# First-half expert results: scattered by token from SBUF instead of gathered from DRAM

## The diff under test

The rows scattered to the experts in the first half are 144 floats instead of 128: behind the 128 values stand 15 marks (2 for the expert chosen third, 1 for the one chosen second, 0 otherwise) and the token's place. From these DVE computes for each loaded block of the first half the place of each of its rows in a DRAM tensor ordered by token (`target`; padding rows get a place out of bounds). A result block of the first half is copied within SBUF (`held`), GpSimd scatters it by token in two indirect DMAs (`send_result`, 64 in all), and SP loads each of the first four groups back with one plain DMA. The row numbers (`back_rows`) and gathers are computed for the second half alone. The last scatters of rows no longer wait for `xs_lo_ready`. DVE combines the first groups later.

```diff
+    AMONG = 2
+    EXT = E + 1
+    ROW = D + EXT
+    NOWHERE = 1 << 20
+    BACK_ROWS = GB * K * P
...
+    zd = nc.dram_tensor("outs_by_token", [HALF * BACK_ROWS, D], F32)
... SP, load_rows
                 if u >= NX:
                     sp.wait_ge(turned, u - NX + 1)
+                    sp.wait_ge(targeted, min(u - NX + 1, NB))
... SP, store_rows
+                if half == 0:
+                    if u == 0:
+                        sp.wait_ge(st_done, B * HG)
+                    sp.dma_start(held[u], y_rows[u % NY]).then_inc(rows_out[u % NY], 16)
+                    return
... SP, after the last store_rows
+            sp.wait_ge(results_out, NB * BC * 16)
+            for j in range(HALF):
+                sp.dma_start(back[j], zd[j * BACK_ROWS:(j + 1) * BACK_ROWS, :].rearrange("(p m) d -> p m d", p=P)).then_inc(back_in[j], 16)
... GpSimd
+            def send_result(n):
+                u, c = divmod(n, BC)
+                if c == 0:
+                    pool.wait_ge(rows_out[u % NY], 16 * (u // NY + 1))
+                    pool.wait_ge(targeted, u + 1)
+                nc.gpsimd.indirect_dma_start(zd[:, :], bass.IndirectOffsetOnAxis(ap=place_of[:, u, c:c + 1], axis=0), held[u][:, c, :], None,
+                                             bounds_check=HALF * BACK_ROWS - 1, oob_is_err=False).then_inc(results_out, 16)
...
             later = [(NG - 3, m) for m in range(1, GB * K)] + [(r, m) for r in (NG - 2, NG - 1) for m in range(GB * K)]
-            given = u = 0
-            while given < len(later):
-                pool.wait_ge(xs_lo_ready, u + 1)
-                for r, m in later[given:given + (2 if u % 3 == 2 else 1)]:
-                    scatter(r, m, m + 1)
-                    given += 1
-                if u == 1:
+            for n, (r, m) in enumerate(later):
+                if r == NG - 1 and m == 0:
+                    for q in range(AMONG):
+                        send_result(q)
+                scatter(r, m, m + 1)
+                if n == 2:
                     pow2(NG - 1)
-                if 20 <= u < 20 + PADS:
-                    pad_rows(1, u - 20)
-                u += 1
-            given = 0
-            for u in range(NB + 1, NU):
-                pool.wait_ge(xs_lo_ready, u + 1)
-                for n in range(given, given + 1 + u % 2):
-                    gather(n)
-                given = n + 1
-            for n in range(given, NG * GB * K):
+                if r == NG - 1 and m >= GB * K - PADS - 2 and m < GB * K - 2:
+                    pad_rows(1, m - (GB * K - PADS - 2))
+            for q in range(AMONG, NB * BC):
+                send_result(q)
+            for n in range(HALF * GB * K):
                 gather(n)
... DVE, place
+                if r < HALF:
+                    dve.wait_ge(picks_round, 1)
+                    nc.vector.scalar_tensor_tensor(xn2_sent[:, r * GB:(r + 1) * GB, D:D + E], picked[:, :, 2, :], 2.0, picked[:, :, 1, :],
+                                                   ALU.mult, ALU.add).then_inc(marked, 1)
... DVE
+            def target(u):
+                of = [expert(u, i) for i in range(2 if paired(u) else 1)]
+                size = BC // len(of)
+                got = x_rows[0][u % NX]
+                for i, e in enumerate(of):
+                    some = slice(i * size, (i + 1) * size)
+                    ins = nc.vector.scalar_tensor_tensor(place_of[:, u, some].unsqueeze(2), got[:, some, bass.ds(e + D, 1)], float(GB),
+                                                         got[:, some, ROW - 1:ROW], ALU.mult, ALU.add)
+                ins.then_inc(targeted, 1)
... DVE, loop over the blocks
-                if 17 <= u < 17 + BACK:
-                    back_rows(u - 17)
+                for n in range(3) if u == 0 else (u + 2,):
+                    if n < NB:
+                        target(n)
...
-                    back_rows(u - NB - 10 + BACK)
+                    back_rows(u - NB - 10)
... DVE, shared expert
-                for i in ((0,), (1,), (2,), (3,), (4,), (5,), (), (6,))[j]:
+                for i in ((), (), (0,), (1, 2), (3,), (4,), (), (5,))[j]:
                     for k in range(K):
                         combine(i, k)
+            for k in range(K):
+                combine(NG - 2, k)
             for b in range(GB):
                 combine_last(b)
```

More of the change, by code:

```diff
@@ L62, in flamingo_kernel @@
     PAD_ROWS = 4
+    AMONG = 2
     PADS = P // (BT // BLK * PAD_ROWS)
-    TABLE = 6
+    TABLE = 3
+    MOVES = 3
+    EXT = E + 1
+    ROW = D + EXT
+    NOWHERE = 1 << 20
+    BACK_ROWS = GB * K * P
     PIECES = -(-NCH // 4)
     TABLE_AT = HALF * GB + 9
-    xd = [nc.dram_tensor(f"rows_by_expert{h}", [HALF_ROWS, D], F32) for h in range(2)]
+    xd = [nc.dram_tensor(f"rows_by_expert{h}", [HALF_ROWS, (ROW, D)[h]], F32) for h in range(2)]
     qd = nc.dram_tensor("q_split", [2, P, 2, GT], F32)
     kd = nc.dram_tensor("k_split", [2, P, 2, GK], F32)
-    yd = [nc.dram_tensor(f"outs_by_block{h}", [NB * BLK, D], F32) for h in range(2)]
+    yd = nc.dram_tensor("outs_by_block", [NB * BLK, D], F32)
+    zd = nc.dram_tensor("outs_by_token", [HALF * BACK_ROWS, D], F32)
     def paired(u):
@@ L77, in rounds, with top_slot @@
         return n * (2 * 16 if r == PAIRED else 16)
+    def top_slot(r):
+        return r % 2 if r < HALF else 2 + r - HALF
     def wholes(u):
@@ L87, in sem, with xn2 @@
             return ctx.enter_context(nc.semaphore(name))
+        def xn2(n):
+            return xn2_half[n * P // BT][:, n % (BT // P), :]
         x_all = sb("x_all", [P, B, D])
-        xn2_all = sb("xn2_all", [P, B, D])
+        xn2_flat = sb("xn2_flat", [P, BT // P * ROW + BT // P * D])
+        xn2_sent = xn2_flat[:, 0:BT // P * ROW].rearrange("p (b d) -> p b d", d=ROW)
+        xn2_half = [xn2_sent[:, :, 0:D], xn2_flat[:, BT // P * ROW:].rearrange("p (b d) -> p b d", d=D)]
         w2_all = sb("w2_all", [P, E * CR * P])
@@ L98, in flamingo_kernel @@
         w1 = sb("w1", [P, 2, NCH, P], F32R)
-        w_raw = sb("w_raw", [P, 2, 4, P])
+        raw_flat = sb("raw_flat", [P, NX * BC * ROW])
+        w_raw = raw_flat[:, 0:2 * 4 * P].rearrange("p (r c f) -> p r c f", r=2, c=4)
         b1c = sb("b1c", [P, CS + E * CR])
@@ L120, in flamingo_kernel @@
         pad_steps = con[:, at + SLOTS + NT + 3:at + SLOTS + NT + 3 + PADS]
+        at += SLOTS + NT + 3 + PADS
+        token_places = con[:, at:at + BT // P]
         after_r = sb("after_r", [P, P], F32R)
@@ L128, in flamingo_kernel @@
         tanh_g = sb("tanh_g", [P, 2])
-        zeros = sb("zeros", [P, PAD_ROWS * D])
+        zeros = sb("zeros", [P, PAD_ROWS * ROW])
         stats1 = sb("stats1", [P, GB, 6])
@@ L153, in flamingo_kernel @@
         top = scored[:, :, E:E + 8]
-        top_at = sb("top_at", [P, NG, GB, 8], U32)
-        shifted, expd = (sb(n, [P, GB, E + K]) for n in ("shifted", "expd"))
+        top_at = sb("top_at", [P, 2 + HALF, GB, 8], U32)
         late_shifted = sb("late_shifted", [P, 2 * GB, E + K])
+        shifted, expd = (late_shifted[:, i * GB:(i + 1) * GB] for i in range(2))
         total, inverse = (sb(n, [P, 2 * GB]) for n in ("total", "inverse"))
@@ L170, in flamingo_kernel @@
         pad_at = sb("pad_at", [P, 2 * PADS], I32)
-        moved = sb("moved", [P, 2, 3, E])
+        moved = sb("moved", [P, MOVES, E])
+        place_of = oT[:].rearrange("p u t -> p (u t)")[:, 2 * 2 * S - NB * BC:2 * 2 * S].bitcast(I32).rearrange("p (u c) -> p u c", c=BC)
         where, past = (m.rearrange("p (t k e) -> p t k e", k=K, e=E) for m in (x2T[:, 0:GB * HALF // 2 * K * E],
@@ L182, in flamingo_kernel @@
         xs_hi, xs_lo = ([q_flat[:, (2 * m + r) * BLK:(2 * m + r + 1) * BLK] for r in range(2)] for m in range(2))
-        raw_flat = w_raw[:].rearrange("p r c f -> p (r c f)")
-        x_rows = [raw_flat[:, r * BLK:(r + 1) * BLK].rearrange("p (c d) -> p c d", c=BC) for r in range(NX)]
+        x_rows = [[raw_flat[:, r * BC * ROW:r * BC * ROW + BC * d].rearrange("p (c d) -> p c d", c=BC) for r in range(NX)] for d in (ROW, D)]
         p_flat = probs[:].rearrange("p r t -> p (r t)")
@@ L194, in flamingo_kernel @@
         back_q = q_stack[:].bitcast(F32).rearrange("p u g t -> p (u g t)")
-        back = [b.rearrange("p (m d) -> p m d", m=GB * K) for b in [v_flat[:, r * GBACK:(r + 1) * GBACK] for r in range(2)]
-                + [back_k[:, r * GBACK:(r + 1) * GBACK] for r in range(5)] + [back_q[:, 0:GBACK]]]
+        back = [b.rearrange("p (m d) -> p m d", m=GB * K) for b in [back_k[:, r * GBACK:(r + 1) * GBACK] for r in range(HALF)]
+                + [v_flat[:, r * GBACK:(r + 1) * GBACK] for r in range(2)] + [back_q[:, r * GBACK:(r + 1) * GBACK] for r in range(2)]]
+        HELD_K = 5 * GBACK // BLK
+        held = [h.rearrange("p (c d) -> p c d", c=BC) for h in [back_k[:, u * BLK:(u + 1) * BLK] for u in range(HELD_K)]
+                + [back_q[:, 2 * GBACK + u * BLK:2 * GBACK + (u + 1) * BLK] for u in range(NB - HELD_K)]]
```

(104 more changed lines are left out.)

14 lines of the change are left out of this document (7 added, 7 removed).

## The computation

```python
x = x + tanh(g_xattn) * xattn(layernorm(x), ctx)      # 32 sequences x 128 tokens x 128, 16 heads
# then the mixture of experts on h = layernorm(x), 4096 tokens:
weights = softmax(h @ gW + gb)                          # 15 experts
topv, topi = top_k(weights, 3)
router = sum over the 3 chosen e: topv * (gelu(h @ rW1[e] + rb1[e]) @ rW2[e] + rb2[e])
shared = gelu(h @ sW1 + sb1) @ sW2 + sb2
x = x + tanh(g_ffn) * (shared + router + h)
```

## The kernel as it stood

| | |
|---|---|
| median of 3 runs | 405.18 us (405.01 to 405.26) |
| the profiled execution's own time | 404.24 us |
| its span in the profile | 402.4 us |
| PE busy | 357.3 us (89%) |
| DVE busy | 281.3 us (70%) |
| ACT busy | 260.6 us (65%) |
| POOL busy | 236.5 us (59%), 252 instructions |
| DMA | 65.35 MB, mean 162 GB/s |

### Its profile

One profiled execution on the slowest core, in us unless ns is written; L12 is line 12 of the kernel. 1 busy time (PEld: TensorE's weight loads), 2 busy tenths in 40 slices (PEclk: granted clock), 3 DMA queues, 4 the chain that ended last, 5 costly groups with the idle time before them and its releaser, 6 DMA issues.

```text
span 402.4 us, 11376 instructions
## 1 busy us (share of the span) xinstructions
PE 357.3 (89%) x3726; PEld 316.5 (79%) x3726; DVE 281.3 (70%) x961; ACT 260.6 (65%) x592; POOL 236.5 (59%) x252
## 2 busy tenths in 40 slices
PE   3559999999999999999999999799999989999900
PEld 1237877878787878787899999799999978989900
DVE  6165877888978887876775777638877533788671
ACT  4338889888988897687776656546656656654200
POOL 6770111146767575777377757207777777777771
PEclk9969999999999999999999999989999999999965
DMA  4557755636564555744566668566878842333330
GB/s 150 134 149 207 251 138 181 164 129 163 191 177 153 151 176 154 262 124 128 177 179 198 213 201 235 156 188 187 236 229 225 231 117 54 89 95 79 103 92 28
DMA packets 58977, 65.35 MB, mean 162 GB/s; under 512 B 9156, under 2 KB 49092, under 8 KB 58920
## 3 DMA queue, kind: packets, MB, share of 16 engines
q1 hardware_dynamic: 51560, 49.30, 41.7%
q0 software_dynamic: 6992, 14.98, 13.5%
q10 hardware_dynamic: 368, 0.34, 0.4%
HBM read 38.48 MB, written 25.76 MB: 160 GB/s over the span
## 4 chain that ended last, share of the span: by engine, by line
PE 55%; POOL 19%; issue 8%; DVE 7%; DMA 6%; ACT 2%; SPq 1%; ACTq 1%; POOLq 0%; DVEq 0%
POOL k_heads L659 13%; PE psum L1588 10%; PE psum L1422 9%; PE psum L1439 7%; PE psum L1402 4%; PE psum L1545 3%; PE psum L1560 2%; POOL q_stack L659 2%; DVE max_cols L946 2%; DMA q_stack<-q_split 2%; POOL rows_by_expert L588 2%; PE psum L1563 2%; PE psum L1369 2%; PE psum L1564 2%; PE psum L1565 2%
## 5 line engine op out<-in xcount | busy, mean ns | idle before, releaser
L588 POOL DMA_INDIRECT rows_by_expert<-xn_all,row_of x96 | 95.7, 997 | 45.1 <-ACT probs L742 18.6
L845 ACT ACTIVATE probs<-psum,b1c 128x256 f32<-128x256 f32 (+1 forms) x160 | 58.7, 429 | 30.2 <-PE psum L1565 22.6
L742 ACT ACTIVATE probs<-psum 77x512 f32<-77x512 f32 x128 | 68.7, 588 | 3.1 <-PE psum L1422 1.7
L1588 PE MATMUL psum<-w_all,probs 128*128 x512 | 68.5, 277 | 0.3 <-ACT probs L845 0.3
L659 POOL DMA_INDIRECT k_heads<-outs_by_block,back_row x60 | 57.9, 965 | 18.3 <-issue 17.4
L1588 PEld LDWEIGHTS psum<-w_all,probs 128*128 128x128 f32 x512 | 63.4, 194 | 0.6 <-issue 0.5
L946 DVE TENSOR_REDUCE max_cols<-psum 128x4 fp32r<-128x312 f32 x128 | 55.3, 474 | 8.0 <-PE psum L1402 7.6
L1422 PE MATMUL psum<-q_stack,k_heads 128*77 128x128 f32 x512 | 53.4, 240 | 0.5 <-ACT q_stack L734 0.3
L1422 PEld LDWEIGHTS psum<-q_stack,k_heads 128*77 128x77 f32 x512 | 42.6, 148 | 12.6 <-issue 5.6
L1115 DVE TENSOR_TENSOR probs<-psum,probs 128x256 f32<-128x256 f32 (+1 forms) x80 | 28.2, 369 | 33.4 <-PE psum L1588 32.8
L1402 PE MATMUL psum<-k_heads,q_stack 128*128 128x312 f32 x128 | 38.4, 379 | 6.2 <-DMA q_stack<-q_split 5.8
(11 more groups left out here) (176 smaller groups left out, 761.5 us busy)
## 6 DMA issues: line engine op xcount, KB each, us to landing
outs_by_block<-probs SPq DMA_DIRECT2D x64, 128.0 KB
w_raw<-rows_by_expert SPq DMA_DIRECT2D x48, 128.0 KB
q_stack<-q_split SPq DMA_DIRECT2D x21, 256.0 KB
pair_w<-in_w_chunks SPq DMA_DIRECT2D x32, 128.0 KB
q_split<-q_parts SPq DMA_DIRECT2D x7, 512.0 KB, 3.3
k_heads<-k_split SPq DMA_DIRECT2D x90, 39.0 KB
k_split<-w_all SPq DMA_DIRECT2D x8, 312.0 KB, 2.3
x_all<-in_x SPq DMA_DIRECT2D x8, 256.0 KB, 5.0
```

The costliest lines, as they stand in the source:

```text
L588: nc.gpsimd.indirect_dma_start(xd[half][:, :], bass.IndirectOffsetOnAxis(ap=row_of[:, r, m:m + 1], axis=0), xn2_all[:, r * GB + m // K, :] ...
L742: nc.scalar.activation(probs[0:KV, n % 2, hg * 512:(hg + 1) * 512], st_ps[hg % 2][0:KV, :], ACT.Exp, scale=SCALE).then_inc(exp_done, 1)
L845: ins = nc.scalar.activation(hid[u % 2][:, c, i * size:(i + 1) * size], psum[:, 2 + c, i * size:(i + 1) * size], ACT.Gelu, bias=b1c[:, bas ...
L1588: ins = nc.tensor.matmul(psum[:, 4 + u % 2 * 2, b * P:(b + 1) * P], hid[u % 2][:, c, b * P:(b + 1) * P], w2_all[:, bass.ds(of[b % len(of)] ...
```

## Forecast, written ahead of the run

GpSimd was taken to set the end: 17 us of idleness and a 2.84 us gap go, 16 operations (20.5 us) come, the last gather starts 0.9 us sooner, the tail stays. Predicted 404.5 us, range 401.5 to 409.5.

## Timing with the edit

Slower: a run takes 1.4% more time than it did.

The changed kernel takes 409.9 us (median of four runs, 407.77 to 413.32) against 405.22 us before (405.01 to 405.31): a ratio of 1.0137, 95% interval 1.0073 to 1.0201. It is slower. Measured a second time, again beside the kernel before, it took 405.93 us (ten runs) against 403.82 us: 1.0059, interval 1.0028 to 1.0091. Both intervals lie above 1; the size is between 0.6 and 1.4%.

The account below looks back on a forecast made before the run.

Parts of the forecast that it names:

- GpSimd issues almost back to back and sets the end: From the routed blocks to the end: GpSimd close to full, about 1.28 us per operation, and setting the end.
- the sends need not wait: Ahead of the gathers: sends need only blocks long finished, so the 2.84 us gap and 17 us of idleness go.
- TensorE's wait for scattered rows: In the middle: TensorE's one such wait, 1.8 us, mostly goes, but wins nothing, since GpSimd ends later.
- a balance near zero: At GpSimd's last gather: it starts at 392.2 us instead of 393.07, so 0.9 us are won.
- The step that failed first: GpSimd from 204.03 us: 32 scatters, 4 pads and 64 sends at 1.28 us each take 128 us.
- The second term: Behind the last gather's start: the tail to the span's end, 9.3 us, stays as it was.
- The third: Gathers start at about 332 us, some 2 us after the last block's store; VectorE's place instructions stay off the path.
- The reordered combination: On VectorE: some tenths of a us may be lost to wider rows and to combining in another order.
- The rival that was named: Limit check costs 0.1 us more per send; 64 sends move gathers 6.4 us, to about 411 us; slower had chance 0.35.

## Review

### Why the prediction was wrong

**The main cause.** GpSimd sets the end in both kernels, and the change puts 16 more indirect DMAs into its run, which then has next to no idle time left. Ahead of the gathers stand 100 operations of 1.30 us instead of 37, 63 x 1.30 = 81.9 us more. In return 48 gathers of 1.28 us go (61.4 us), and 19.3 us of idle time: 17.09 us ahead of the first gather and 2.84 us among the scatters, each less the 0.3 us that stand between any two. That is a loss of 1.1 us, and 1.1 us more come behind the last gather. The count was tested by itself: with 16 of the 64 sends left out (so their results are missing; two side effects of the change, told below, are mended) the kernel took 398.75 us against 403.82 us before, ratio 0.9854; with all sends that version took 406.2 against 403.38 us, ratio 1.0085. In the two profiles the gathers start 4.7 us sooner without the 16 sends and the span is 5.8 us shorter; the ratios differ by some 9 us, and what makes the rest was not found.

**What was right.** It was forecast that GpSimd issues almost back to back and sets the end, and that the sends need not wait. Both hold. That TensorE's wait for scattered rows would mostly go did not come true (1.9 us in the first profile of the changed kernel against 1.8 before), and no run shows what it is worth. The forecast of a balance near zero (0.9 us won) was a difference of two large numbers, and its sign hung on small sizes.

**The step that failed first: 1.28 us for each scatter and send.** From 204.03 to 254.31 us, 37 operations, the whole gap of 2.84 us was taken off, although 0.30 of it is the spacing that every operation has, and the spacing behind the last one was left out. Done rightly it is (254.61 - 204.03 - 2.54) / 37 = 1.30 us. The sends took 1.29 us for the most part, 1.31 on the mean, start to start. The 100 operations ahead of the gathers took 129.9 us in the first profile of the changed kernel and 130.2 in the second (the gap ahead of the gathers taken off), not 128: some 2 us, and with them the forecast gain is a loss.

**The second term: that the 9.3 us from the start of the last gather to the end of the span stay.** They grew. This table has, for each profiled kernel, the time from GpSimd's first scatter behind the attention to the start of its last gather, that start, the span, what lies between the two, how long after that start VectorE's last combination of gathered results ends, and the indirect DMAs of GpSimd:

| kernel | scatter to last gather | last gather | span | behind it | VectorE ends | indirect DMAs |
|---|---|---|---|---|---|---|
| before | 189.0 | 393.07 | 402.4 | 9.3 | 3.6 | 200 |
| before, VectorE's combinations as late as in the change | 187.3 | 391.18 | 400.5 | 9.3 | 6.3 | 200 |
| changed, both side effects mended, 16 sends left out | 185.9 | 389.20 | 398.3 | 9.1 | 3.9 | 200 |
| the change, first | 193.2 | 399.26 | 409.7 | 10.4 | 8.3 | 216 |
| the change, second | 191.3 | 394.29 | 404.7 | 10.4 | 6.3 | 216 |
| changed, combinations spread | 190.6 | 392.62 | 403.0 | 10.4 | 3.8 | 216 |
| changed, places computed earlier | 190.1 | 394.98 | 405.5 | 10.5 | 3.8 | 216 |
| changed, both of these mended | 189.8 | 393.66 | 404.1 | 10.4 | 3.7 | 216 |

What lies there is not the last combination or store. The DMA view of the kernel before from 396 us to its end, in 40 equal slices of 0.16 us (busy tenths of the DMA engines):

```profile
DMA  0000000001930000000000000000000000000000
```

The last store has landed at 398 us and the span ends at 402.4. The length goes with the number of indirect DMAs and not with VectorE's end. What GpSimd does in it, the profile doesn't name.

**The third: that the gathers start some 2 us after the last block is stored, and that VectorE's place instructions stay off the path.** They do not stay off it. The change makes blocks late: a load waits for the places of the block four earlier, and those places were computed only behind the result of the block two before that one. From the first block's result to the last it took 130.5 to 134.0 us in three profiles with late places, and 126.2 to 127.3 us in three where the places were computed earlier (127.7 before). This held the gathers up by 4.05, 1.3 and 0.1 us and so varies from run to run. It is not what the loss needs: with places earlier alone the kernel still took 407.61 us against 403.38 (ratio 1.0109), since then the sends end last.

**The reordered combination, "some tenths".** In the first profile it looks like the culprit: TensorE waits 2.0 us, VectorE ends 11 us later than before, and the chain of waits ends in VectorE. Put alone into the kernel before, that order cost nothing that could be measured (ratio 0.9995, 0.9958 to 1.0032), and spreading the combinations in the changed kernel gave back nothing that could be measured (1.0080). In the first profile the last store has landed at about 408.9 us, 0.8 us ahead of the span's end.

**The rival that was named,** 0.1 us more for a send with a limit check, rested on no row. It has the right sign and less than half the size: 1.29 us (1.31 on the mean) against 1.27 for scatters. Whether the check makes the difference, no run separates.

**The sum, mended:** -0.9 (the forecast gain), +1.9 for the 100 operations and +1.1 for the tail make +2.1 us, against 2.1 us measured the second time and 2.8 us with both side effects mended. That it fits the second time to a tenth is luck: that profile also has a gap of 1.3 us ahead of its gathers. The first time 4.7 us were measured. In that profile (411.46 us, 7.3 us of span more than the profile before) 4.05 us are the gap of late blocks, 1.1 the tail and 0.1 GpSimd's operations against those and the idle time of before, so there the late blocks weigh most; the last 2.0 us stand ahead of the first scatter, whose start lay between 202.07 and 206.03 us over the eight profiles, and no run ties that to the change. The two measurements (1.0137 and 1.0059) overlap, and how often the late blocks bite was not settled. The forecast range ended at 409.5 us, and the first median lies 0.4 us above.

The Trainium skill, Perfetto Trace Analysis, section What "DMA-bound" means, counts a kernel as bound on the issuing engine when that engine's track is solid with DMA slices. The trace agrees in part: from 350 to 390 us of the changed kernel GpSimd's track holds 7.6 to 7.7 us of DMA instructions in each 10 us, and 0.30 us of issue behind each fills the rest, with the DMA engines busy 0.20 to 0.38 of that time. The Trainium skill, Perfetto Trace Analysis, section DMA Instruction — SWDGE (GPSIMD), says that the profiled end of such a DMA is the end of its descriptors, not of the data; the trace agrees, with 0.94 us for the last gather of the kernel before and 2.46 us until its rows were there.

### What to carry to other kernels

When an engine that issues small indirect DMAs sets the end, count its operations first: a change that only moves them pays if the idle time that it fills is longer than the operations that it adds. Take the cost of one from start to start, with the spacing in it, because an error of 0.02 us in 100 operations decided the sign here. Before an engine on which the chain of waits ends is blamed, compare its end and the span over several kernels; here the span followed another engine's last operation.

### What the runs showed of the hardware that was not expected

The span ends 9.1 to 9.3 us after the start of GpSimd's last indirect DMA where the kernel has 200 of them, and 10.4 to 10.5 us where it has 216. Within the first group VectorE's last combination ends 3.6 to 6.3 us after that start, within the second 3.7 to 8.3 us. That is about 0.07 us for each additional one, 64 more or fewer not having been tried.

The kernel before, whose four runs beside the first measurement lay within 0.3 us of each other, spread over 5 us (401.16 to 406.18 us) in 29 runs beside four of the later versions.
